# Attention over edges: the rescaling of the carried tile's sums moved from VectorE to ScalarE

**Profiler page.** How to read it: one execution, slowest core, us unless ns; L and a number is a source line. 1 busy time by engine, 2 the same in 40 slices (tenths; PEclk the granted TensorE clock), 3 DMA queues, 4 the chain that set the end, 5 groups by cost and what they waited for, 6 DMA issues and landing times. The chain is left out here.

```text
span 5045.7 us, 82871 instructions
## 1 busy us (share of the span) xinstructions
PE 3844.0 (76%) x17590; PEld 2949.6 (58%) x17591; DVE 3639.9 (72%) x9884; ACT 2224.9 (44%) x5509; POOL 3324.0 (66%) x2955
## 2 busy tenths in 40 slices
PE   2695777777777779999866777777777677777769
PEld 1344555555555568888435555555555476766656
DVE  5696888888888866666557888888888754444458
ACT  0113655565555534444114566555565533333322
POOL 3116666666666548888776666666666378888867
PEclk9897998999889989999988999998999889999989
DMA  3366666666666557777666666666666366666668
GB/s 88 127 202 193 188 188 183 185 181 185 179 185 183 144 134 157 159 159 154 139 142 193 185 188 183 182 183 182 186 184 183 109 144 126 127 126 128 126 169 235
DMA packets 667788, 831.53 MB, mean 165 GB/s; under 512 B 138118, under 2 KB 508226, under 8 KB 667494
## 3 DMA queue, kind: packets, MB, share of 16 engines
q0 software_dynamic: 261248, 480.06, 40.3%
q1 hardware_dynamic: 373387, 320.32, 21.4%
q10 hardware_dynamic: 32860, 28.05, 1.9%
HBM read 753.54 MB, written 124.16 MB: 174 GB/s over the span
## 5 line engine op out<-in xcount | busy, mean ns | idle before, releaser
L853 POOL DMA_INDIRECT kv<-kv_scratch,src_u x1760 | 1768.5, 1005 | 930.9 <-issue 562.2
L1119 PE MATMUL sum_p<-msg,hot_s 128*128 128x273 f32 x3520 | 1124.5, 458 | 550.5 <-DVE sums L985 387.1
L1320 POOL DMA_INDIRECT sum_scratch<-ysum,dest x700 | 1107.3, 1582 | 227.1 <-issue 155.6
L1119 PEld LDWEIGHTS sum_p<-msg,hot_s 128*128 128x128 f32 x3520 | 698.7, 213 | 861.5 <-DVE sums L985 425.8
L1107 PE MATMUL qe<-sums,hot_q 128*128 x3520 | 912.2, 405 | 83.2 <-ACT hot_q L875 62.8
L1107 PEld LDWEIGHTS qe<-sums,hot_q 128*128 128x128 f32 x3520 | 721.3, 208 | 230.4 <-issue 102.8
L985 DVE SCALAR_TENSOR_TENSOR sums<-sums,keep,sum_p 128x273 f32 x880 | 434.3, 493 | 431.8 <-remote 343.8
L884 ACT ACTIVATE hot_s<-iota_f,ndrel_u 128x128 f32<-128x128 f32 x1760 | 558.5, 391 | 184.6 <-remote 142.2
L959 DVE TENSOR_TENSOR prod<-qe,kv 128x1024 f32<-128x1024 f32 x440 | 535.8, 1218 | 65.8 <-DMA kv_scratch<-zero 25.3
L974 DVE TENSOR_TENSOR msg<-kv,turned 128x1024 f32<-128x1024 f32 x440 | 533.0, 1211 | 6.2 <-issue 3.1
L966 DVE TENSOR_REDUCE S<-prod 128x32 f32<-128x1024 f32 x440 | 534.3, 1214 | 0.6
(11 more groups left out here) (248 smaller groups left out, 5019.2 us busy)
## 6 DMA issues: line engine op xcount, KB each, us to landing
drow<-drel_scratch SPq DMA_DIRECT2D x220, 256.0 KB
ea<-in_edge_attr SPq DMA_DIRECT2D x104, 512.0 KB
srow<-in_src_rows SPq DMA_DIRECT2D x104, 512.0 KB
kv<-kv_scratch,src_u POOLq DMA_INDIRECT x1760
kv_scratch<-res SPq DMA_DIRECT2D x100, 256.0 KB
hin<-h_scratch SPq DMA_DIRECT2D x154, 128.0 KB
h_scratch<-res SPq DMA_DIRECT2D x150, 128.0 KB
masks<-mask_scratch SPq DMA_DIRECT2D x110, 128.2 KB
```

Source lines behind the costliest of these rows:

```text
L853: g.indirect_dma_start(out=kv[:, slot, :], out_offset=None, in_=KVd, in_offset=bass.IndirectOffsetOnAxis(ap=src_u[:, par, u:u + 1], axis=0 ...
L1119: ins = pe.matmul(sum_p[i][:, 0:XW], hot_s[:, q % 2, 2 * i + u, :], msg[:, q % 2, 2 * i + u, :], start=(u == 0), stop=(u == 1))
L1320: g.indirect_dma_start(out=sum_d[r], out_offset=bass.IndirectOffsetOnAxis(ap=dest[:, k, j:j + 1], axis=0), in_=ysum[:, k, j, :], in_offset ...
```

**Old kernel.**

| | us |
|---|---|
| time, median of 3 runs | 5046.41 (5043.16 to 5053.92) |
| profiled execution, time | 5047.42 |
| profiled execution, span | 5045.7 |
| PE busy (TensorE matmuls) | 3844.0 (76%) |
| PEld busy (TensorE weight loads, beside the matmuls) | 2949.6 (58%) |
| DVE busy (VectorE) | 3639.9 (72%) |
| ACT busy (ScalarE) | 2224.9 (44%) |
| POOL busy (GpSimd) | 3324.0 (66%) |

**Reference program.**

```python
scores = jnp.einsum('ehd,ehd->eh', q[dst], k[src]) * scale
m = jax.ops.segment_max(scores, dst, num_segments=n)
ex = jnp.exp(scores - m[dst])
z = jax.ops.segment_sum(ex, dst, num_segments=n)
attn = ex / z[dst]
agg = jax.ops.segment_sum(attn[:, :, None] * v[src], dst, num_segments=n)
```

**Change tried.** VectorE multiplied the 256 value columns of the carried tile by the eight head scales in one operation, with `scale` broadcast over the 32 columns of each head, and the eight sums of weights in a second. After the change it does only the second. The first is done by ScalarE as eight activations (Copy with a scale for each partition), one for the 32 columns of each head. ScalarE reads the number of the tile into a register at the start of the period, and does the eight in quarter 1 after it has made the 0/1 matrices for the queries and before it computes the next scale. A semaphore of its own, `rescaled_sums`, tells VectorE's first addition of quarter 1 and ScalarE's next scale that they are done.

```diff
--- before.py
+++ after.py
@@ -760,11 +760,11 @@
 
 
                 scT_s, shift_s, chain_s = s.many(3)
-                exp_s, wT_s, w_s, scale_s, rescaled = s.many(5)
+                exp_s, wT_s, w_s, scale_s, rescaled, rescaled_sums = s.many(6)
                 final_s, final_exp = s.many(2)
                 CK = 16
                 last_mask, in_run, out_run = slice(RW + 2 * P, MW), slice(RW, RW + P), slice(RW + P, RW + 2 * P)
-                DVE_E, PE_E = mybir.EngineType.DVE, mybir.EngineType.PE
+                DVE_E, PE_E, ACT_E = mybir.EngineType.DVE, mybir.EngineType.PE, mybir.EngineType.Activation
 
                 def wait(eng, sem, v):
 
@@ -891,15 +891,29 @@
                                          W[:, par, :, 4 * q:4 * q + 4].rearrange("p r u -> p u r"),
                                          ACT.Copy).then_inc(wcopy_s, 1)
 
+                        def rescale_sums(n, tile):
+
+                            a.wait_ge(scale_s, n)
+                            wait(a, add_s, n * GB - GB)
+                            for h in range(H):
+                                at = sums[:, bass.ds(tile * XW + h * DH, DH)]
+                                ins = a.activation(at, at, ACT.Copy, scale=scale[:, h:h + 1])
+                            ins.then_inc(rescaled_sums, 1)
+
                         def period(n, par, t, ring):
+                            if has_message(n):
+                                carried = registers(ACT_E, nt_dve[0:1, bass.ds(n * GB - 2 * GB + 2, 1)])
                             for q in range(GQ):
                                 if q < 2 and has_scores(n):
                                     hot_for_q(n, q + 2)
                                 elif q >= 2 and has_scores(n + 1):
                                     hot_for_q(n + 1, q - 2)
+                                if q == 1 and has_message(n):
+                                    rescale_sums(n - 1, carried[0])
                                 if q == 1 and has_chain(n):
                                     a.wait_ge(shift_s, n)
-                                    wait(a, rescaled, n * 2 - 2)
+                                    wait(a, rescaled, n - 1)
+                                    wait(a, rescaled_sums, n - 1)
                                     a.activation(scale[:, :], turned[1 - par][:, 2 * P:2 * P + H], ACT.Exp).then_inc(scale_s, 1)
                                     a.activation(ex[:, 0, :], turned[1 - par][:, 0:P], ACT.Exp).then_inc(exp_s, 1)
                                 if q == 2 and has_chain(n):
@@ -1039,9 +1053,6 @@
                             first = tile * XW
                             v.wait_ge(scale_s, n)
                             wait(v, add_s, n * GB - GB)
-                            at = sums[:, bass.ds(first, D)].rearrange("p (h d) -> p h d", d=DH)
-                            v.tensor_tensor(out=at, in0=at, in1=scale[:, :].unsqueeze(2).to_broadcast([P, H, DH]),
-                                            op=ALU.mult).then_inc(rescaled, 1)
                             at = sums[:, bass.ds(first + D, H)]
                             v.tensor_tensor(out=at, in0=at, in1=scale[:, :], op=ALU.mult).then_inc(rescaled, 1)
 
@@ -1055,7 +1066,8 @@
                                     messages(n, par, ring, q)
                                 if adds:
                                     if q == 1:
-                                        v.wait_ge(rescaled, n * 2 - 2)
+                                        v.wait_ge(rescaled, n - 1)
+                                        v.wait_ge(rescaled_sums, n - 1)
                                     add(n, q, 0, tiles[2 * q])
                                 if has_scores(n):
                                     products(n, par, t, ring, q)
```

**After the run.** About level: a run takes 0.36% more time than it did.

The changed kernel is slower: 5064.0 us (median of 10 runs, 5058.86 to 5074.94) against 5047.72 us before (median of 10, 5041.71 to 5053.92). The ratio is 1.0036, with a 95% interval of 1.0026 to 1.0046, so +18 us by the ratio, and +16 us by the medians.

A forecast was written before the change was run, and what follows sets the result against it. The prediction took VectorE to set the attention stage's pace, though with a gap. It counted three quarters of 37 us saved, 27 us: 5046 - 27 = 5019 us, range 5003 to 5048 us.

The forecast's parts named there:

- VectorE as the pace of the attention stage: Attention stage: VectorE, busy 899 of 1,100 us, sets the pace; losing its 0.34 us multiplication in 110 periods frees 37 us.
- The gap of 2.38 us before one of VectorE's additions: Before VectorE's addition at 1531.83: if its unnamed releaser keeps its own pace, VectorE merely waits 0.34 us longer there.
- ScalarE's time at no cost: ScalarE in the attention stage: it waited 4.43 us at this place the period before, so the next scale is not delayed.
- The length of the eight activations: ScalarE's 128x32 activations: some 0.21 us each by columns, 1.7 us for eight if none overlap.
- That the eight are in time for VectorE: ScalarE's eight run from about 1541.0 to 1542.7, before VectorE's addition at 1544.14, or 0.34 us earlier after the change.
- The strongest slower case: ScalarE late; VectorE's addition and the scale slip 0.5 us in 110 periods: 55 less 37 us, 5064 us; slower by >0.2%: 0.12.

**Why the prediction was wrong.**

**VectorE as the pace of the attention stage: wrong, and this is the step that failed.** The prediction read VectorE's 899 busy us of 1,100 as the bound, and counted three quarters of 0.34 us x 110 periods = 37 us as gain. With the multiplication left out on both engines the kernel took 5047.27 us, ratio 0.9999 (0.9989 to 1.0009): the gain was nothing, and VectorE's idle time before its additions grew from 431.8 to 467.5 us instead. The bound was a loop of GpSimd and TensorE. GpSimd gathers keys and values 16 times in a period, every 1.30 us, which makes 20.8 us. In about two pauses a period it waits for a counter that TensorE raises when matmuls are done, and that is seen to rise microseconds after their recorded end; the pauses make up most of the rest to the mean period of 24.5 us. With keys and values loaded by plain transfers from SyncE instead, which also drops GpSimd's waits, the period fell to 20.57 us and the kernel to 4591.56 us (ratio 0.9036), and none of 537 recorded increments of TensorE was over 0.5 us late, where 212 of 314 had been.

**The gap of 2.38 us before one of VectorE's additions, with a releaser that the profile does not name: seen, named as what may eat the gain, and priced, together with periods in which ScalarE is late, at a quarter of it.** It was worth all of it. A gap of that size once a period, before an instruction of the engine that is said to be the bound, was the evidence against the bound. The gap's own releaser should have been followed first: when the addition started, at 1531.83 us, the matmuls that it waits for had been over for some 3 us.

**ScalarE's time at no cost: wrong, the second step that failed.** The prediction gave ScalarE's eight activations no price of their own, since ScalarE had waited 4.43 us at that place in the period before, and concluded that the next scale is not put off. The eight alone, with VectorE neither multiplying nor waiting for them, cost 16.4 us (5063.71 against 5047.27 us). That ScalarE has idle time did not make its time free.

**The length of the eight activations: right in sum, wrong for each.** The prediction had 0.21 us for each and 1.7 us for eight without overlap, from other shapes by columns. One takes 0.307 us, half as much again, but they overlap, and the eight together span 1.79 us. The Trainium skill, page "ScalarE: Activation LUTs", section "What ACT_TABLE_LOAD costs", gives 280 ns plus 0.833 ns a column with a scale or bias read from a pointer, so 307 ns for 32 columns, with neighbours overlapping by about 93 ns; this trace agrees, with a median of 307 ns and 1.79 us for eight.

**That the eight are in time for VectorE: wrong in 25 cases of 110.** They stand behind an activation that makes a 0/1 matrix and waits for a late counter of TensorE, and VectorE waited for the eight in 25 cases, 57.3 us in all. But this was not what the kernel lost. With the eight writing a spare tile and VectorE not waiting for them it took 5063.71 us (ratio 1.0033), the same as the change's 5064.0 us; with the eight moved ahead of that matrix the wait fell to 2.7 us and the time only to 5061.55 us (1.0030).

**Main cause of the slower time: ScalarE's added time in a loop that GpSimd's gathers pace.** Against the kernel with the multiplication of the value columns left out on both engines (5047.27 us) the eight activations alone add 16.4 us, which is the whole loss; beside VectorE's own multiplication they add 10 us (5056.93 us, ratio 1.0025). Where the gathers and their waits are away the same eight add 1.6 us (4579.68 against 4578.09 us), and the change gains 11.9 us against the kernel before with the same transfers (4579.68 against 4591.56 us; four runs of each, which overlap by 1 us). So the cost needs both, ScalarE's time and the gathers. GpSimd's idle time between the gathers goes with the time: 930.9 us before, 929.5 us without the multiplication, 939.3 us with the eight alone, 939.5 us with the eight beside VectorE's multiplication, 946.5 us with the eight moved ahead of the matrix, 950.2 us with the change. Its pauses of over 1 us number 204 and 206 without the eight, and 212 to 214 in the four kernels with them. ScalarE's read of the tile's number into a register came and went with the eight in each of these runs; it takes 0.28 us in ScalarE's sequencer and was not tried alone. Which of ScalarE's later products (the scale, the matrices, the weights) carries the delay to GpSimd was not isolated.

**The strongest slower case gave 5064 us, the time that was measured, by another way.** It let VectorE's addition and the scale slip by 0.5 us a period, 55 us in all, and took off 37 us for VectorE. There was nothing to take off, and VectorE's wait was not the cause; whether a slip of the scale was part of it is open. The equal number is chance.

**Still open.** The runs without gathers took away four things at once: GpSimd as the issuer, the indirect form, scattered rows, and the waits of the gathers for TensorE's counters and for the landing of earlier ones. Which of the first three makes TensorE's increments late was not tried, nor how much of the 489 us comes from the dropped waits alone; nor is shown by what path the increments are held. The 37 us less on VectorE gave only 11.9 and 13.5 us there; a lower granted clock of TensorE and 16 us more of waits before the additions are seen, but how much of the rest they explain is not measured.

**What to carry to other kernels.**

A busy share of 82% with one gap in every round is not a bound: before pricing an instruction's removal, follow the gap to its releaser, and if the record has the awaited work ended microseconds earlier, ask which engine pauses just then. When engines wait for each other in a ring, add up the engine that issues at a fixed distance (here 16 x 1.30 us and its pauses) and see whether this gives the period. A wait that a trace names ("57.3 us for ScalarE") is not a cost until a run without it is faster. Nor is time free on an engine that has idle time: ScalarE was busy for 44% of the span, and 1.79 us more of it in each period cost 16 us.

**What the runs showed of the hardware.**

- TensorE's increments were seen 2.06 us after the recorded end of the matmul on average, 5.4 us in the period shown, while GpSimd issued a gather every 1.30 us, and 165 of the 212 late ones came 1.0 to 1.7 us after its last gather ended. In the same stretch the recorded increments of ScalarE (460) and VectorE (639) were prompt, but for one. Without the gathers the mean for TensorE was 0.01 us. The Trainium skill, page "TensorE: Matmul & The Clock Gate", section "The cost: per-tile semaphore tail", counts some 26 ns for each increment when matmuls on tiles of the array each raise a semaphore; in the runs without gathers nothing longer is seen, in those with gathers it is.
- Once VectorE had hardly a gap (993 of 1,010 us busy), both runs with 0.34 us less of it in a period had a lower granted clock of TensorE in the first attention stage, 0.94 instead of 0.97, and over the whole program 0.925 to 0.929 in their eight executions against 0.936 to 0.945 in the four with it. Only 12 to 14 us of the 37 us were left in the time. That the one made the other was not tested.
